# Attention weights' scales ahead of the second 512 tokens' normalisation, Q/K and V by 512 tokens

### What does this kernel compute?

```python
def _layernorm(x, axis=-1, eps=1e-05): ...
xn = _layernorm(x)                       # x: 2 x 1024 x 512, float32
# attention, 32 heads of 16
q, k, v = split(xn @ w_attn + b_attn)    # w_attn: 512 x 1536
scores = q @ k.T * (1 / 16) + alibi bias # causal
s = softmax(scores) @ v @ w_proj + b_proj
# feed-forward with LoRA: a gate mixes 16 adapters of rank 32 for each 256 tokens
A_eff, B_eff = einsum(gate, lora_A), einsum(gate, lora_B)
g = silu(xn @ kernel + bias + (xn @ A_eff.T) @ B_eff.T + (xn @ A_s.T) @ B_s.T)
out = x + s * g
```

### Which lines change?

On VectorE the maxima and the scales come right after the first block's normalisation, and the second block's moments are taken in two pairs of tiles within the two steps over TensorE (`meanwhile`); its normalisation follows the scales. The loads follow that order: the weights for the maxima ahead of the second block, the second half of the first heads' Q/K weights ahead of the third and fourth blocks. TensorE computes Q/K and V of the first 512 tokens before it transposes the second block; the last two blocks are transposed after Q/K and V of the first 1024 tokens. ScalarE's order of roots, pieces, copies and evictions follows, and GpSimd fills the constant rows first.

```diff
@@ sync: loads
             sp.dma_start(ident16[:, :], ident16_d).then_inc(s_ident, 16)
-            load_x(1, 0, 4, s_x[1])
             sp.dma_start(watt[:, 0:4 * SEQ], w_qk.rearrange("g (k a) n -> (g k) (a n)", k=P // (2 * DTS))).then_inc(s_watt[0], 16)
             sp.dma_start(watt[:, 4 * SEQ:6 * SEQ], w_v.rearrange("(p a) n -> p (a n)", p=P)).then_inc(s_watt[1], 16)
             sp.dma_start(bqk_all[:, :], b_qk).then_inc(s_bqk, 16)
+            load_x(1, 0, 4, s_x[1])
             sp.dma_start(alibi_in, alibi_d.rearrange("g a (h n) -> (g a h) n", n=SEQ)).then_inc(s_alibi, 16)
             load_wqk(0, 0)
             load_wv(0)
+            load_wqk(1, 0)
             load_x(2, 0, 4, s_x[2])
             load_x(3, 0, 4, s_x[3])
-            load_wqk(1, 0)
@@ tensor
-            def transposes(i):
+            def transposes(i, then=None):
 
                 for t in range(4):
+                    if t == 2 and then:
+                        then()
...
             transposes(0)
-            transposes(1)
             in_row(3, 0)
             on_all(3, 0)
+            pe.wait_ge(s_xte, 4)
+            qk_all(0, 0)
+            v_all(0)
+            transposes(1)
             pe.wait_ge(s_xte, 8)
-            qk_all(0, 0)
+            qk_all(0, 1)
+            v_all(1)
+            qk_all(1, 0)
             transposes(2)
-            qk_all(0, 1)
-            v_all(0)
-            transposes(3)
             in_row(4, 1)
-            for t in range(4):
-                v_part(0, 0, 4, t, 4)
-                if t == 1:
-                    on_all(4, 1)
-            qk_all(1, 0)
+            transposes(3, lambda: on_all(4, 1))
             pe.wait_ge(s_xte, NT)
             lora_prep(lambda: qk_all(1, 1))
@@ scalar
             roots(0)
             first_pieces(0)
-            roots(1)
             transposed(0)
-            first_pieces(1)
-            transposed(1)
             act.wait_ge(s_scale, 1)
             wqk_out(0, 0)
+            roots(1)
             wv_out(0)
+            first_pieces(1)
+            wqk_out(0, 1)
+            qk_out(0, 0, 0, CH)
             roots(2)
-            wqk_out(0, 1)
+            v_out(0, 0, 0, 4)
+            transposed(1)
+            roots(3)
             first_pieces(2)
-            qk_out(0, 0, 0, CH)
-            roots(3)
-            transposed(2)
             qk_out(0, 0, CH, CH)
             first_pieces(3)
-            v_out(0, 0, 0, 4)
+            v_out(0, 0, 4, 4)
+            transposed(2)
             transposed(3)
-            v_out(0, 0, 4, 4)
             act.wait_ge(s_scale, 2)
@@ vector
-            def over_all(n, i):
+            def over_all(n, i, meanwhile=lambda half: None):
 
                 dve.sem_inc(s_col, 1)
+                meanwhile(0)
                 over_row(n, i)
+                meanwhile(1)
                 dve.wait_ge(s_row, 2 * i + 2)
...
+            moments(0, range(4))
+            normal(0)
+            dve.memset(onesf[:, :], 1.0)
+            dve.memset(largest[:, 2:3], 0.0)
+            for part, (lo, hi) in enumerate(((0, 4 * SEQ), (4 * SEQ, 6 * SEQ))):
+                dve.wait_ge(s_watt[part], 16)
+                largest_to(part, watt[:, lo:hi])
+            dve.wait_ge(s_bqk, 16)
+            largest_to(2, bqk_all[:, :], 2 * DTS)
+            over_all(3, 0, lambda half: moments(1, range(2 * half, 2 * half + 2)))
...
+            scales(0, 2, qk_units)
+            normal(1)
+            for i in (2, 3):
+                moments(i, range(4))
+                normal(i)
             dve.wait_ge(s_lora, 16 * 9)
@@ gpsimd
-            last_pieces(0)
-            last_pieces(1)
             constant_rows(0)
             constant_rows(1)
+            last_pieces(0)
             weights_split(0, wqks[0], wqk[0])
             weights_split(0, wvs, wv)
+            last_pieces(1)
             weights_split(0, wqks[1], wqk[1])
             last_pieces(2)
             last_pieces(3)
```

More of the change, by code:

```diff
@@ L1328, in scales, with moments @@
                     then()
-            for i in range(4):
-                dve.wait_ge(s_x[i], 16)
-                for t in range(4):
+            def moments(i, tiles):
+                for t in tiles:
+                    if t == 0:
+                        dve.wait_ge(s_x[i], 16)
                     if i == 0 and t == 2:
@@ L1335, in _, with normal @@
                     dve.bn_stats(stats[:, t, :], xin[i][:, t, :]).then_inc(s_stats, 1)
+            def normal(i):
                 dve.wait_ge(s_stats, 5 * i + 4)
@@ L1348, in _ @@
                                       ALU.subtract, ALU.mult).then_inc(s_xn, 1)
[L1349 to L1364, removed]
+            moments(0, range(4))
[8 more added lines that the diff above has]
+            over_all(3, 0, lambda half: moments(1, range(2 * half, 2 * half + 2)))
+            dve.tensor_reduce(bound[:, 1:2], at_all[0][:, P:P + 2], AX.X, ALU.max).then_inc(s_large, 1)
+            link_large()
+            dve.tensor_scalar(bound[:, 0:1], bound[:, 1:2], float(HID), at_all[0][:, P + 2:P + 3],
+                              ALU.mult, ALU.add).then_inc(s_large, 1)
+            link_large()
+            scales(0, 2, qk_units)
[3 more added lines that the diff above has]
+                normal(i)
             dve.wait_ge(s_lora, 16 * 9)
```

### What did one profiled run look like?

One profiled execution on the slowest core, in us unless ns is written; L12 is line 12 of the kernel. 1 busy time (PEld: TensorE's weight loads), 2 busy tenths in 40 slices (PEclk: granted clock), 3 DMA queues, 4 the chain that ended last, 5 costly groups with the idle time before them and its releaser, 6 DMA issues.

```text
span 680.9 us, 17693 instructions
## 1 busy us (share of the span) xinstructions
PE 633.0 (93%) x7401; PEld 317.8 (47%) x7401; DVE 521.6 (77%) x884; ACT 439.9 (65%) x589; POOL 219.4 (32%) x180
## 2 busy tenths in 40 slices
PE   2389999999999999999999999999999999999996
PEld 1247533446444454545455454545454544443333
DVE  6986377676888888788788878887887887775657
ACT  3574111118787867787777778687868776767660
POOL 3657301101621232034114112420241135426985
PEclk9879999999999999999999999999999999999999
DMA  8941431230112110221112111202141122023543
GB/s 321 288 120 49 101 102 48 96 110 33 53 55 66 48 64 9 76 62 57 45 45 70 36 65 33 94 10 75 45 136 65 52 71 92 11 76 122 189 144 132
DMA packets 48507, 57.29 MB, mean 84 GB/s; under 512 B 19492, under 2 KB 25900, under 8 KB 48172
## 3 DMA queue, kind: packets, MB, share of 16 engines
q1 hardware_dynamic: 46124, 51.97, 23.8%
q10 hardware_dynamic: 2304, 4.20, 1.7%
HBM read 28.95 MB, written 9.10 MB: 56 GB/s over the span
## 4 chain that ended last, share of the span: by engine, by line
PE 80%; DVE 11%; POOL 2%; issue 2%; ACT 2%; DMA 2%; SPq 0%; ACTq 0%; DVEq 0%
PE accp L881 19%; PE fillp L782 13%; PE fillp L820 11%; PE stp L857 10%; DVE tops L1436 7%; PE stp L939 7%; PE fillp L797 6%; PE fillp L989 4%; PE stp L865 3%; PE fillp L831 2%; POOL qks L1641 1%; PE stp L948 1%; PE stp L738 1%; PE stp L720 1%; DVE stats L1335 1%
## 5 line engine op out<-in xcount | busy, mean ns | idle before, releaser
L1436 DVE TENSOR_REDUCE tops<-fillp 128x4 f32<-128x512 f32 x576 | 371.4, 686 | 108.3 <-PE fillp L820 75.7
L1235 ACT ACTIVATE probs<-stp,exp_scale 128x1024 f32<-128x1024 f32 (+3 forms) x384 | 331.0, 896 | 72.1 <-PE stp L865 58.7
L881 PE MATMUL accp<-probs,va 128*32 128x512 f32 (+3 forms) x1536 | 163.6, 498 | 0.7 <-DVE raw L1472 0.7
L857 PE MATMUL stp<-qks 53*128 53x512 f16 (+3 forms) x768 | 128.3, 329 | 0.2
L820 PE MATMUL fillp<-qks 51*128 51x512 f16 (+3 forms) x832 | 119.4, 313 | 8.4 <-DVE tops L1436 8.4
L782 PE MATMUL fillp<-xs,wqks 128*128 128x256 f16 (+1 forms) x696 | 97.0, 290 | 5.3 <-POOL wqks L1649 5.3
L857 PEld LDWEIGHTS stp<-qks 53*128 53x128 f16 x768 | 37.7, 93 | 96.2 <-issue 57.5
L1629 POOL CAST pieces<-qk 128x512 f16<-128x512 f32 x32 | 19.5, 611 | 194.8 <-ACT qk L1131 194.8
L782 PEld LDWEIGHTS fillp<-xs,wqks 128*128 128x128 f16 x696 | 64.3, 99 | 30.9 <-issue 13.7
L820 PEld LDWEIGHTS fillp<-qks 51*128 51x128 f16 x832 | 42.2, 93 | 73.3 <-DVE tops L1436 64.8
L865 PE MATMUL stp<-maskb,identb 64*128 64x64 bf16 (+1 forms) x1024 | 64.0, 202 | 0.0
(11 more groups left out here) (178 smaller groups left out, 560.1 us busy)
## 6 DMA issues: line engine op xcount, KB each, us to landing
qks<-pieces SPq DMA_DIRECT2D x192, 64.0 KB
g_d<-probs ACTq DMA_DIRECT2D x16, 256.0 KB, 2.0
att<-raw SPq DMA_DIRECT2D x32, 128.0 KB
sc<-inv_d SPq DMA_DIRECT2D x7, 512.0 KB
probs<-in_L_attn_hidden_states SPq DMA_DIRECT2D x2, 1024.0 KB, 11.3
att<-w_qk SPq DMA_DIRECT2D x1, 2048.0 KB, 12.1
wqk<-w_qk SPq DMA_DIRECT2D x8, 256.0 KB, 2.9
xs<-g_d SPq DMA_DIRECT2D x2, 1024.0 KB, 6.5
```

Source lines behind the costliest of these rows:

```text
L857: m = pe.matmul(stp[pairs.n % 2][:, j, 0:w], k_of(u, j, ROWS_ALL, pair, kb * P, (kb + 1) * P), q_of(u, j, ROWS_ALL, pair, (c + 1) * CH - w ...
L881: m = pe.matmul(accp[VC * h:VC * (h + 1), CH - w:CH], va[b][:, kb, g * HG + h, :], probs[(exps.n // 2 - 1) % 3][:, h, 0:w], start=(kb == 0 ...
L1235: act.activation(buf[:, 2 * pair:2 * pair + 2, 0:w], stp[i % 2][:, :, 0:w], ACT.Exp, scale=exp_scale[:, 0:1]).then_inc(s_exp, 1)
L1436: dve.tensor_reduce(tops[:, at:at + CT], bank[:, :].rearrange("p (s n) -> p s n", n=P), AX.X, ALU.max)\
```

### What were the times without the change?

| what | before |
|---|---|
| median of 3 runs | 681.94 us (681.89 to 682.21) |
| profiled execution, its own time | 682.82 us |
| span of the profile | 680.9 us |
| TensorE / VectorE / ScalarE / GpSimd busy | 93% / 77% / 65% / 32% |
| granted TensorE clock, mean of 30 to 40 us | 0.62 |
| granted TensorE clock, mean of 50 to 60 us | 1.00 |
| issue of the load of `w_qk` for the maxima | 3.18 us |
| constant rows on GpSimd (four memsets) | 23.21 to 26.83 us |
| one V part of 512 tokens (48 matmuls, from 46.01 us) | 2.84 us |
| eviction of V (ScalarE, at 48.97 us) | 0.71 us |
| first LoRA transposes (L714) start in the chain of waits | 58.63 us |

### Did it help?

The edit cost 0.58% of the run time.

| what | before | after |
|---|---|---|
| median | 681.91 us (681.60 to 683.43, 8 runs) | 686.44 us (684.41 to 687.18, 8 runs) |
| ratio after / before | | 1.0058 (95% interval 1.0049 to 1.0067) |
| profiled execution, its own time | 682.82 us | 686.46 us |
| span of the profile | 680.9 us | 684.6 us |
| granted TensorE clock, mean of 30 to 40 us | 0.62 | 1.00 |

What follows compares the result with a forecast made beforehand. A relay between engines, not one engine, was taken to bound the kernel: scales 4.9 us earlier, most lost in a longer relay, LoRA stage at 56.6 instead of 58.63 us, 2.0 us gained; 679.9 us, range 677.8 to 682.4.

Steps and rivals of the forecast that it cites:

- the scales of the attention weights: VectorE's chain from the maxima to the last scale: ready near 25.0 us instead of 29.77.
- the first Q/K: TensorE's first Q/K multiplication, after the scales: to begin near 27.7 us instead of 32.57.
- The load of the weights: Weights load ahead of the second tokens' 1 MB: landing about 3 us sooner, near 12 us; maxima start 4.6 us earlier.
- a 3x3 multiplication of VectorE: In VectorE's chain to the scales: 2.22 us shrinks to 0.2, as GpSimd's constant rows are done at the start.
- The rule that the end moves with the start of the LoRA stage: TensorE works almost without gaps from the first LoRA transposes, so the end moves with their start, before at 58.63 us.
- the sum: Relay times after the scales: V's copies to 40.2, Q/K, V, Q/K to 48.5, eight ScalarE copies to 56.6 us.
- the last copies no longer hide under V and Q/K: ScalarE's eight last copies, 7.5 us, come after Q/K, V and Q/K; most of the early 4.9 us is lost.
- The way named for the other side: V at low clock, later normalisation waits on ScalarE, last copies end near 60: 683.3 us; slower had chance 0.15.

### Why was the prediction wrong?

The forecast was 679.9 us, 2.0 us faster, with a range of 677.8 to 682.4; the kernel became 0.58% slower.

- **What held.** The forecast reckoned the scales of the attention weights ready near 25.0 us and the first Q/K near 27.7; they came at 24.12 and 26.92. The load of the weights landed 9.0 us after its issue instead of 12.1, and a 3x3 multiplication of VectorE shrank from 2.22 to 0.22 us beside an idle GpSimd. Q/K, V and Q/K, expected done at 48.5, were done at 46.35. The rule that the end moves with the start of the LoRA stage (TensorE's transposes of the LoRA weights and the products behind them) held too, once the stage's own length is counted: 3.65 us late at the end of its products, 3.7 at the end of the kernel.
- **The step that failed.** From the last of these Q/K the sum went straight on to the transposes of the last two blocks and ScalarE's eight copies of them, done at 56.6 us, by ScalarE's and TensorE's times alone. Between the two blocks stands the row step of the LoRA maxima (TensorE's transpose of VectorE's maxima of the feed-forward and LoRA weights and the gate), which the change itself had moved ahead of the last block's transposes. It waits for VectorE, and VectorE's way to these maxima was not in the sum: that wait was put at nothing, and it was 6.40 us. The last block's transposes waited behind the row step, and the LoRA transposes began at 60.12 us instead of 56.6 (58.63 in the kernel before).
- **Main cause of the slower kernel: VectorE ended these maxima 4.51 us later than in the kernel before,** at 54.43 instead of 49.92, though it began the normalisation of the last block 1.44 us earlier (39.60 instead of 41.04). The new order moves GpSimd's second fp16 pieces of the third and fourth blocks onto the time of VectorE's last normalisation (4.45 us instead of 2.25) and of its four copies of the LoRA gate (4.48 instead of 0.74): 2.20 and 3.74 us more, less the 1.44. Each copy takes 1.10 us, as one of GpSimd's operations does (4.49 us for four); with GpSimd held back until they were done, the same copies took 1.71 us, and the ratio to the kernel before fell from 1.0058 to 1.0017. With the copies alone moved behind the maxima, it fell to 1.0022, 2.5 us less; with the row step alone moved behind the last transposes, to 1.0017. So the greater part of the loss needs both, a late VectorE and work behind the wait for it. That GpSimd stretches the normalisation too is read from the traces; no run took that overlap away by itself.
- **Read with the Trainium skill.** The Trainium skill, in "SBUF — State Buffer" under "Who interferes with whom", says that VectorE's copies and tensor-scalar operations can run in a mode with two ports, and that then the one of VectorE and GpSimd that comes first shuts the other out for a whole instruction. In the same place the Trainium skill says that on trn2 VectorE's reductions never contend with GpSimd. The traces agree: the reductions over 2048 elements take 2.29 us with GpSimd at work or idle, the copies 0.19 or 1.10 us. In which mode the copies ran, no trace shows.
- **Second cause: the clock.** The forecast gave the LoRA stage the full clock. TensorE, idle for 6.40 us and busy only 4.41 of the 10 us from 50 to 60, was granted 0.52 there, and the LoRA transposes took 3.68 us instead of 1.75, the products behind them 7.14 instead of 6.91: 2.2 of the 3.7 us by which the profiled spans differ. With TensorE's three long waits in this stretch filled with matmuls that nobody reads, the clock read 1.00 and the ratio was 1.0038 with VectorE still late, so by timed runs the clock is worth about 1.4 us there; with the gate copies moved as well, the same filling took the ratio from 1.0022 to 0.9988, 2.3 us. With 54 such matmuls in the wait ahead of the row step alone, the LoRA transposes still took 3.40 us, behind a wait of 2.11 us for ScalarE's last copies. Such a wait need not cost the clock: with GpSimd held back it was 2.16 us in the profiled execution, and the clock stayed at 1.00.
- **The miss in numbers.** From 679.9 to 686.4 are 6.5 us: 3.5 in the start of the LoRA stage (60.12 instead of 56.6), 2.2 in its low clock, and some 0.9 because the sum took its 2.0 us off the median of 681.9, while the 58.63 us that it started from belong to an execution of 682.82. No trace of a faster execution of the kernel before was taken, so where it gains the 0.9 us is not shown.
- **What was right but too small to see.** That the last copies no longer hide under V and Q/K was in the forecast. Once VectorE is less late, they leave a wait of 2.2 to 2.5 us, and behind it the clock falls in some executions and not in others. With the copies moved and the waits filled, the kernel took 681.12 against 682.21 us (ratio 0.9988, 0.9979 to 0.9998), and the LoRA transposes began 2.1 us before the 58.63 of the kernel before: the gain of 2.0 us that was forecast was there at that point, at the price of acting on both causes. The medians show 1.1 us of it, which fits the 0.9 us by which the execution of the 58.63 lies over its median.
- **The way named for the other side** (V at the low clock, last copies near 60 us, 683.3 us) had the right end for the copies, by luck: its reason was wrong, as V ran at 2.84 us, as before, and it too left out the low clock behind.

What decides, at nearly the same work ahead of the LoRA stage, whether the full clock is granted (0.79 from 50 to 60 us with the gate copies moved, 1.00 with GpSimd held back) stays open, and so does the half microsecond that the kernel with its waits filled loses far behind this stage.

### What carries over to other kernels?

When a list of work is reordered, write down for each wait in it who must come first, and redo the sum for that engine too, with what will now run beside it: here VectorE's short copies met GpSimd's second pieces and took 3.7 us more than before. Put a wait on a late side chain behind the work that does not need it: with the row step back behind the last transposes the ratio fell from 1.0058 to 1.0017. A new wait can also cost TensorE its clock in the stage behind, here 1.4 to 2.3 us by the runs with filled waits; count that stage at both levels of the clock. And compare the execution that was profiled with the median before a start time of it goes into a sum: here they lay 0.9 us apart.

### What did the runs show of the hardware?

A chain of short copies on VectorE beside back-to-back operations on GpSimd advances by one copy for each of GpSimd's operations. After the change GpSimd's operations start at 45.03, 46.14 and 47.26 us and VectorE's copies at 45.12, 46.24 and 47.35, 1.10 us for a copy of 0.19, so four small copies took 3.7 us more. GpSimd paid nothing for them (4.49 us for its four operations, 4.50 before); beside the normalisation both were longer, GpSimd's four operations 5.12 us and VectorE's four 4.45 instead of 2.25.

Executions of one kernel can differ by 3 us (681.38 to 684.6 in 10 runs, with GpSimd held back until the copies were done), where TensorE waits ahead of the LoRA stage. Those of the kernel before, which has no such wait there, lay between 681.63 and 683.5 in 25 runs, and five with TensorE's waits filled between 684.48 and 684.83. That the waits make the spread is likely but not shown.
